# Routing weights transposed one expert pair later, the first group's reads prepared earlier, and VectorE's hid_lo taken ahead of its attention steps

## Chip, core and metric

The kernel runs on one core of one Trainium2 chip. The time is the device time of one execution in microseconds (us), the median of several. TensorE does the matrix products, ScalarE activations and rounding copies, VectorE and GpSimd elementwise work, SyncE issues the transfers.

## What is computed

The input `x` has 128 sequences of 64 time points and 7 channels. Per sequence and time step a depth-4 signature is built and projected to 128 values. Then comes one attention block within each sequence, and a mixture-of-experts layer with a shared part:

```python
def _L0_ffn_ref(x, w_gate, w1, w2, w3, w_sg, w_su, w_sd):
    ...
    scores = xf @ w_gate.T
    top_vals, top_idx = jax.lax.top_k(scores, TOP_K)
    expert_weights = jax.nn.softmax(top_vals, axis=-1)
    comb = jnp.zeros(scores.shape, xf.dtype).at[jnp.arange(T)[:, None], top_idx].set(expert_weights)
    x1 = jax.nn.silu(jnp.einsum('td,eid->tei', xf, w1))
    x3 = jnp.einsum('td,eid->tei', xf, w3)
    y = jnp.einsum('tei,eid->ted', x1 * x3, w2)
    routed = jnp.einsum('ted,te->td', y, comb)
    shared = jax.nn.silu(xf @ w_sg.T) * (xf @ w_su.T) @ w_sd.T
    return (routed + shared).reshape(orig_shape)
h = _L0_tok_ref(x, L0_tok_W, L0_tok_b)
h = h + _L0_attn_ref(_layernorm(h, axis=-1), L0_attn_Wq, L0_attn_Wk, L0_attn_Wv)
h = h + _L0_ffn_ref(_layernorm(h, axis=-1), ...)
```

There are 64 experts of inner width 64; each token uses six.

## The kernel before, in words

**Stage 1** (to about 472 us) walks over 63 time steps for all 128 sequences at once. GpSimd advances the signature, VectorE makes its last level and sums the products, TensorE transposes and projects. Each step's token rows `h_sb` (three ring slots) are stored by SyncE to `h_tokens` in DRAM.

**Stage 2** (the rest) takes 16 groups of 8 sequences (504 tokens). A group has an attention part for its four pairs of sequences, named by steps: `var1`, `rstd1`, `xn1` (first normalisation of `h_tok`), `pe_xnT`, `pe_pT`, `pe_score`, `sub`, `exp`, `pe_v`, `v`, `pe_out`, `h2`, `var2`, `rstd2`, `xn2`, `pe_x2T` (second normalisation and its transposes), `pe_gate`, `top`, `gsub`, `taken`, `gexp`, `comb` (routing weights), `pe_combT`, `combT` (their transposes and the copy out of PSUM). Then come 34 expert pairs q = 0 to 33 (0 and 1 are the shared part), 128 hidden rows each. The attention steps of group g+1 run inside the pair loop of group g; the table `RUN` says behind which pair each step stands. All engines' queues are written by hand, in this order.

Arithmetic is float32 in two rounded parts, high and low, so each product is three matmuls. Per pair q:

- TensorE (`up`, `down`): x1 by L1034, L1035, L1044, x3 by L1040, L1041, L1048, then the down product of pair q-4 by L1073, L1074, L1076. Nine matmuls of 504 columns. The first x3 matmul waits until the x3 slot's last user has its low part: `X3_SLOT` gives slot q % 4 up to pair 27, then 0, 1, 2, 0, 1, 2. So pair 31 waits for the low part of pair 28, pair 32 for 29, pair 19 for 15.
- ScalarE: `silu` of q (`sig`, L577), then `high_part` of q-1 (`hid_hi`, L583).
- GpSimd: `scale` of q (`scaled` = `sig` times the routing weights `cbb`, L454), both in SBUF.
- VectorE: `hidden` of q (x3 times `scaled`, in place in PSUM, L859), then any attention step that `RUN` puts there, then `low_part` of q-1 (`hid_lo`, L864), which reads PSUM.

Routing weights: `combT` is stored to DRAM (L334) and read back broadcast over 64 partitions in batches of four pairs, two transfers of 504 KB each (L345), into two `cbb` slots. For group 0 nothing can be read ahead, as its weights are made just before.

Between the stages group 0 runs its attention alone. Buffers of stage 2 lie on those of stage 1; `h_tok` comes first, on `ws_hi`, which TensorE reads to the end of stage 1. VectorE clears `h_tok`, `att`, `yT` and `score` then (L736 to L748), and SyncE reads group 0's rows once all stores have landed (L317).

Of the kernel before, what the change touches and what calls it, by code (L numbers as in the profile page):

```python
# [23 lines left out]
F32R = mybir.dt.float32r  # L24
# [4 lines left out]
P = 128  # L29
NB = 128  # L30
T = 63
C = 8
D = 128
# [49 lines left out]
def audio_tower(nc, x, tgrid, wt, bias, wq, wk, wvt, wgt, ffw, out):  # L83
# [6 lines left out]
    with ExitStack() as ctx:  # L90
        def sem(name):
            return ctx.enter_context(nc.semaphore(name))

        def sb(name, shape, dt=F32, scope=ctx):
            return scope.enter_context(nc.sbuf_tensor(name, shape, dt))
# [40 lines left out]
        s1.close()  # L136
        p1.close()

        h_tok = sb("h_tok", [P, PT, D])
        st = sb("st", [P, PT, 6])  # L140
# [5 lines left out]
        xn = sb("xn", [P, PT, D])  # L146
        xnT = sb("xnT", [P, PT, P])
        pT = sb("pT", [P, PT, P])
        att = sb("att", [P, PT, P])
        mx = sb("mx", [P, PT])  # L150
        sm = sb("sm", [P, PT])
        rs = sb("rs", [P, PT])
        v_sb = sb("v_sb", [P, PT, D])
        h2 = sb("h2", [P, PT, D])
        x2n = sb("x2n", [P, GT])
        h2_kept = sb("h2_kept", [P, PT, D])
        combT = sb("combT", [P, PT // 2, TT])
        score = sb("score", [P, PT, NE + 2])
        taken = sb("taken", [P, PT, NE + 2])
        top = sb("top", [P, PT, 8])  # L160
        ex = sb("ex", [P, PT, NE])
# [5 lines left out]
        x_hi = sb("x_hi", [P, GT], F32R)  # L167
        x_lo = sb("x_lo", [P, GT], F32R)
        cbb = sb("cbb", [P, 2, BATCH, GT])
        sig = sb("sig", [P, 2, GT])  # L170
        scaled = sb("scaled", [P, 2, GT])
        hid_hi = sb("hid_hi", [P, HID_SLOTS, GT], F32R)
        hid_lo = sb("hid_lo", [P, HID_SLOTS, GT], F32R)
        yT = sb("yT", [P, PT, 2, TP])
# [37 lines left out]
        s_pe = sem("s_pe")  # L212
        s_ac = sem("s_ac")
        s_zero = sem("s_zero")
        s_qk = sem("s_qk")
        s_xhi = sem("s_xhi")
        s_xlo = sem("s_xlo")
        s_comb = sem("s_comb")
        s_cbb = [sem("s_cbb0"), sem("s_cbb1")]
        s_x1 = sem("s_x1")  # L220
        s_x3 = sem("s_x3")
        s_y = sem("s_y")
# [33 lines left out]
        def _(sp):  # L256
# [44 lines left out]
            def store_h(i, j, t, last):  # L301
                sp.wait_ge(s_acc, (t + 1) * C)
                sp.dma_start(h_dram[:, t, :], h_sb[:, j, :]).then_inc(s_hst[j], 16)

            load_chunk(0)
            with sp.Fori(0, CHUNKS - 1) as i:
                for j in range(RING):
                    store_h(i, j, i * RING + j, False)
                load_chunk(i + 1)
            with sp.Fori(0, T // RING - CHUNKS + 1) as n:  # L310
                i = n + CHUNKS - 1
                for j in range(RING):
                    store_h(i, j, i * RING + j, False)

            def load_group(g):
                for b in range(2):
                    sp.dma_start(h_tok[b * TP:b * TP + T, :, :], h_load[g, b]).then_inc(s_load, 16)  # L317
# [5 lines left out]

            for j in range(RING):
                sp.wait_ge(s_hst[j], 16 * (T // RING))
            sp.wait_ge(s_zero, 1)
            load_group(0)
            sp.wait_ge(s_dv, DV["h2"])
            load_group(1)

# [5 lines left out]
            def load_batch(g, k, wait=True):  # L336

                if k == 0:
                    sp.wait_ge(s_comb, (g + 1) * 32)
                if wait:  # L340
                    sp.wait_ge(s_sc, g * (NQ - 2) + (k - 1) * BATCH)
                e = 2 * BATCH * k
                for b in range(2):
                    rows = comb_dram[g, e + b:e + 2 * BATCH:2, :]
                    sp.dma_start(cbb[b * NE:(b + 1) * NE, k % 2, :, :],  # L345
                                 rows.unsqueeze(0).to_broadcast([NE, BATCH, GT])).then_inc(s_cbb[k % 2], 16)

            def first_batches(g, wait):
                store_comb(g)
                load_batch(g, 0, wait)  # L350
                load_batch(g, 1, wait)
                load_batch(g, 2)

# [19 lines left out]
        def _(pool):  # L373
# [62 lines left out]
                    state(i, j, i * RING + j, False)  # L436


            pool.wait_ge(s_zero, 2)
# [7 lines left out]
            def scale(g, q):  # L447

                n = g * NQ + q
                k = (q - 2) // BATCH  # L450
                pool.wait_ge(s_silu, n + 1)
                pool.wait_ge(s_cbb[k % 2], 32 * (g * (NBATCH // 2) + k // 2 + 1))
# [169 lines left out]
        def _(dve):  # L622
# [110 lines left out]


            dve.wait_ge(s_u, HALVES * T)
            nc.vector.memset(h_tok[:], 0.0).then_inc(s_zero, 1)  # L736
            dve.wait_ge(s_acc, C * T)
            dve.wait_ge(s_clo, CHUNKS)
            dve.wait_ge(s_s3, T + 1)
            for j in range(RING):  # L740
                dve.wait_ge(s_hst[j], 16 * (T // RING))
            nc.vector.memset(att[:], 0.0)
            nc.vector.memset(yT[:], 0.0)
# [3 lines left out]
            nc.vector.memset(spare[:], 0.0).then_inc(s_out, 1)  # L747
            nc.vector.memset(score[:], SENTINEL).then_inc(s_zero, 1)  # L748
            dve.wait_ge(s_zero, 2)

            def ts(o, i, a, b, op0, op1):
                return nc.vector.tensor_scalar(o, i, a, b, op0, op1)
# [14 lines left out]
            def dve_step(g, name):  # L767
                base = g * N_DV
                if name == "var1":
                    dve.wait_ge(s_load, g * 32 + 32)  # L770
# [351 lines left out]

HI_LAG, LO_LAG = 1, 1
N_PRE = 10

DV = {}
_n = 0
for _name, _ops in (("var1", 8), ("xn1", 4), ("sub", 4), ("v", 4), ("h2", 1), ("var2", 8), ("xn2", 4),
# [39 lines left out]
```

## Time and profile before

| | us |
|---|---|
| median of 3 runs (1804.06 to 1806.17) | 1804.26 |
| the profiled execution, its own time | 1805.27 |
| its span, first to last instruction | 1803.5 |

| engine | busy us | share of the span |
|---|---|---|
| TensorE matmul | 1703.6 | 94% |
| VectorE | 1313.6 | 73% |
| GpSimd | 987.1 | 55% |
| ScalarE | 840.5 | 47% |

The profile cuts the span into 40 slices. TensorE is at nine tenths or more in all but four: the first, the last (eight tenths), and the two from 451 to 541 us, at six tenths, which hold the change of stages and the start of group 0. TensorE's granted clock rounds to full outside those two; short falls hide in that rounding. Each engine takes its instructions in order, so a wait holds all behind it.

### The profile page before, as it was taken

Reading aid. Unit: us, or ns where it says so; the run is one execution under the profiler, and the core shown is the slowest. Engines: PE = TensorE matmul, PEld = TensorE weight load, DVE = VectorE, ACT = ScalarE, POOL = GpSimd, SP = SyncE. Lnnn points to the kernel's source line nnn. Section 1 sums busy time; section 2 is a strip of 40 time slices with the busy share of each in tenths; the row PEclk is TensorE's granted clock in tenths of the full one; section 3 lists DMA queues with packets and bytes.
Section 4 is the critical chain, followed back from the end, with each engine's and each line's share of the span. In section 5 each row is a group of like instructions: output and inputs, shape, how many; then the busy total and the mean of one; then the engine's idle time right before and its main releaser. Section 6 shows DMA issues by size and latency. Waiting matters only on the chain.

```text
span 1803.5 us, 30227 instructions
## 1 busy us (share of the span) xinstructions
PE 1703.6 (94%) x7808; PEld 1387.6 (77%) x7808; DVE 1313.6 (73%) x2986; ACT 840.5 (47%) x1475; POOL 987.1 (55%) x1104
## 2 busy tenths in 40 slices
PE   5999999999669999999999999999999999999998
PEld 4888888888557877787877878787877878787787
DVE  7888887888447676777777676777767676777765
ACT  2111111111036565556656556556656655555654
POOL 6666666655135555555555555565555555555555
PEclk9999999999779999999999999999999999999999
DMA  3011000000035445545444545454544554454453
GB/s 93 28 29 37 27 29 27 27 10 9 12 84 116 107 102 116 118 107 112 115 110 101 121 102 116 104 122 104 120 100 100 120 116 109 97 125 108 107 116 83
DMA packets 104239, 157.14 MB, mean 87 GB/s; under 512 B 11060, under 2 KB 101428, under 8 KB 104216
## 3 DMA queue, kind: packets, MB, share of 16 engines
q1 hardware_dynamic: 104216, 156.87, 37.5%
q8 instruction: 10, 0.16, 0.0%
q14 instruction: 13, 0.11, 0.0%
HBM read 146.49 MB, written 10.32 MB: 87 GB/s over the span
## 4 chain that ended last, share of the span: by engine, by line
PE 65%; issue 17%; DVE 9%; POOL 5%; ACT 1%; DMA 1%; POOLq 0%; DVEq 0%; SPq 0%; ACTq 0%
PE u_ps L908 6%; PE u_ps L910 6%; PE u_ps L909 6%; POOL scaled L454 5%; PE x_ps L1034 4%; PE x_ps L1040 4%; PE x_ps L1035 4%; PE x_ps L1044 4%; PE y_ps L1076 4%; PE y_ps L1074 4%; PE x_ps L1041 4%; PE y_ps L1073 4%; PE x_ps L1048 4%; PE u_ps L930 3%; PE ta_ps L917 2%
## 5 line engine op out<-in xcount | busy, mean ns | idle before, releaser
L454 POOL TENSOR_TENSOR scaled<-sig,cbb 128x504 f32<-128x504 f32 x512 | 663.7, 1299 | 594.3 <-ACT sig L577 477.6
L859 DVE TENSOR_TENSOR x_ps<-x_ps,scaled 128x504 f32<-128x504 f32 x512 | 351.7, 687 | 355.0 <-POOL scaled L454 354.5
L577 ACT ACTIVATE sig<-x_ps 128x504 f32<-128x504 f32 x544 | 322.4, 593 | 285.9 <-PE x_ps L1044 207.6
L583 ACT ACTIVATE hid_hi<-x_ps 128x504 fp32r<-128x504 f32 x544 | 322.3, 592 | 226.8 <-DVE x_ps L859 204.4
L864 DVE TENSOR_TENSOR hid_lo<-x_ps,hid_hi 128x504 fp32r<-128x504 f32 x544 | 365.0, 671 | 0.5
L1040 PE MATMUL x_ps<-x_hi,w_hi 128*128 128x504 f32 x544 | 218.3, 401 | 21.0 <-DVE hid_lo L864 21.0
L1034 PE MATMUL x_ps<-x_hi,w_hi 128*128 128x504 f32 x544 | 233.7, 430 | 0.0
L1041 PE MATMUL x_ps<-x_hi,w_lo 128*128 128x504 f32 x544 | 215.4, 396 | 0.0
L1076 PE MATMUL y_ps<-hid_lo,w_hi 128*128 128x504 f32 x544 | 215.1, 395 | 0.2 <-DVE hid_lo L864 0.2
L1035 PE MATMUL x_ps<-x_hi,w_lo 128*128 128x504 f32 x544 | 215.3, 396 | 0.0
L1074 PE MATMUL y_ps<-hid_hi,w_lo 128*128 128x504 f32 x544 | 214.8, 395 | 0.0
L1073 PE MATMUL y_ps<-hid_hi,w_hi 128*128 128x504 f32 x544 | 214.7, 395 | 0.0
L1048 PE MATMUL x_ps<-x_lo,w_hi 128*128 128x504 f32 x544 | 214.4, 394 | 0.0
L1044 PE MATMUL x_ps<-x_lo,w_hi 128*128 128x504 f32 x544 | 213.9, 393 | 0.0
L488 ACT ACTIVATE at_hi<-ta_ps 128x512 fp32r<-128x512 f32 x63 | 37.8, 600 | 372.3 <-PE t_ps L919 372.3
L908 PE MATMUL u_ps<-ws_hi,at_hi 128*128 128x512 f32 x504 | 203.1, 403 | 4.7 <-DVE at_xy L693 4.7
L705 DVE SCALAR_TENSOR_TENSOR h_sb<-u_ps,slot,h_sb 128x128 f32<-128x128 f32 x504 | 176.5, 350 | 30.4 <-PE u_ps L930 14.0
L910 PE MATMUL u_ps<-ws_lo,at_hi 128*128 128x512 f32 x504 | 197.4, 392 | 0.0
L909 PE MATMUL u_ps<-ws_hi,at_lo 128*128 128x512 f32 x504 | 196.7, 390 | 0.0
L1040 PEld LDWEIGHTS x_ps<-x_hi,w_hi 128*128 128x128 f32 x544 | 103.6, 190 | 54.0 <-DVE hid_lo L864 31.4
L1034 PEld LDWEIGHTS x_ps<-x_hi,w_hi 128*128 128x128 f32 x544 | 104.3, 192 | 24.7 <-issue 4.7
L1044 PEld LDWEIGHTS x_ps<-x_lo,w_hi 128*128 128x128 f32 x544 | 103.7, 191 | 24.2
(123 smaller groups left out, 2438.9 us busy)
## 6 DMA issues: line engine op xcount, KB each, us to landing
cbb<-routing_weights SPq DMA_DIRECT2D x256, 504.0 KB, 6.2
chunk<-ffw SPq DMA_DIRECT2D x16, 408.0 KB, 3.3
h_tokens<-h_sb SPq DMA_DIRECT2D x63, 64.0 KB, 1.5
h_tok<-h_tokens SPq DMA_DIRECT2D x32, 126.0 KB
out<-y_sb SPq DMA_DIRECT2D x32, 126.0 KB
ws_raw<-wt SPq DMA_DIRECT2D x4, 512.0 KB, 4.8
routing_weights<-combT SPq DMA_DIRECT2D x32, 63.0 KB, 2.1
ws_raw<-wt SPq DMA_DIRECT2D x3, 256.0 KB
```

The source lines that it names most:

```text
L454: nc.gpsimd.tensor_tensor(scaled[:, q % 2, :], sig[:, q % 2, :], cbb[:, k % 2, (q - 2) % BATCH, :], ALU.mult).then_inc(s_sc, 1)
L577: nc.scalar.activation(sig[:, q % 2, :], x1_ps[:, q % 2, 0:GT], ACT.Silu).then_inc(s_silu, 1)
L583: nc.scalar.activation(hid_hi[:, k, :], x3_ps[:, X3_SLOT[q], 0:GT], ACT.Copy).then_inc(s_hi, 1)
L859: nc.vector.tensor_tensor(hid, hid, factor, ALU.mult).then_inc(s_h, 1)
L864: nc.vector.tensor_tensor(hid_lo[:, k, :], x3_ps[:, X3_SLOT[q], 0:GT], hid_hi[:, k, :].bitcast(F32), ALU.subtract).then_inc(s_lo, 1)
L908: nc.tensor.matmul(o, lhs_hi, rhs_hi, start=first, stop=False)
L909: nc.tensor.matmul(o, lhs_lo, rhs_hi, start=False, stop=False)
L910: return nc.tensor.matmul(o, lhs_hi, rhs_lo, start=False, stop=last)
L1034: nc.tensor.matmul(o, w(0, q, w_hi), x_hi[:], start=True, stop=False)
L1040: nc.tensor.matmul(o, w(1, q, w_hi), x_hi[:], start=True, stop=False)
L1041: nc.tensor.matmul(o, w(1, q, w_lo), x_hi[:], start=False, stop=False)
L1044: nc.tensor.matmul(x1_ps[:, q % 2, 0:GT], w(0, q, w_hi), x_lo[:], start=False, stop=True).then_inc(s_x1, 1)
```

## The change

Three parts. **(a)** `pe_combT` and `combT` move from behind pair 29 to behind pair 30. **(b)** VectorE does `low_part(q-1)` straight behind `hidden(q)`, ahead of the attention step. **(c)** For group 0, the stage-2 buffers are laid out anew (`h_tok`, `att`, `yT`, `score` now on `ws_raw`, free since the start), GpSimd clears those four behind its last stage-1 step, and SyncE reads `h_tok` in three portions: rows 0 to 59, 60 and 61, then row 62 of each sequence. Its first batch of routing weights is read in eight transfers of one pair each, with one semaphore per pair.

```diff
@@ SyncE
-            with sp.Fori(0, T // RING - CHUNKS + 1) as n:
+            with sp.Fori(0, T // RING - CHUNKS) as n:
...
+            def load_rows(rows):
+                sp.wait_ge(s_zero, 4)
+                for j in range(RING):
+                    sp.wait_ge(s_hst[j], 16 * len(range(j, rows.stop, RING)))
+                for b in range(2):
+                    sp.dma_start(h_tok[b * TP + rows.start:b * TP + rows.stop, :, :],
+                                 h_load[0, b, rows.start:rows.stop]).then_inc(s_load, 16)
+            load_rows(range(0, T - RING))
+            for j in range(RING):
+                store_h(T // RING - 1, j, T - RING + j, True)
+                if j == RING - 2:
+                    load_rows(range(T - RING, T - 1))
+            load_rows(range(T - 1, T))
...
-            load_group(0)
...
+            def first_pairs():
+                sp.wait_ge(s_comb, 32)
+                for i in range(BATCH):
+                    for b in range(2):
+                        sp.dma_start(cbb[b * NE:(b + 1) * NE, 0, i, :],
+                                     comb_dram[0, 2 * i + b:2 * i + b + 1, :].to_broadcast([NE, GT])).then_inc(s_first[i], 16)
@@ GpSimd
+            nc.gpsimd.memset(h_tok[:], 0.0).then_inc(s_zero, 1)
+            nc.gpsimd.memset(att[:], 0.0).then_inc(s_zero, 1)
+            nc.gpsimd.memset(score[:], SENTINEL).then_inc(s_zero, 1)
+            nc.gpsimd.memset(yT[:], 0.0).then_inc(s_zero, 1)
...
+                if isinstance(g, int) and g == 0 and k == 0:
+                    pool.wait_ge(s_first[q - 2], 32)
+                else:
+                    pool.wait_ge(s_cbb[k % 2], 32 * (g * (NBATCH // 2) + k // 2 + k % 2))
@@ VectorE
-            nc.vector.memset(h_tok[:], 0.0).then_inc(s_zero, 1)
...
+            dve.wait_ge(s_zero, 4)
+            dve.wait_ge(s_load, 16 * N_LOAD)
...
                     hidden(g, q)
+                    if q >= LO_LAG:
+                        low_part(g, q - LO_LAG)
+                    elif prev:
+                        low_part(g - 1, NQ - LO_LAG + q)
                     if attention:
                         for name in NAMES:
                             if q == RUN[name]:
                                 dve_step(g + 1, name)
-                    if q >= LO_LAG:
-                        low_part(g, q - LO_LAG)
-                    elif prev:
-                        low_part(g - 1, NQ - LO_LAG + q)
@@ the table RUN
-       "taken": 26, "gexp": 26, "comb": 27, "pe_combT": 29, "combT": 29}
+       "taken": 26, "gexp": 26, "comb": 27, "pe_combT": 30, "combT": 30}
```

VectorE's queue around the second normalisation of the next group (pair 22), before; L859 is `hidden`, L864 `low_part`:

```order
L859 TENSOR_TENSOR x_ps<-x_ps,scaled 128x504 [waits s_sc]
L762 REGISTER_ALU
L752 TENSOR_SCALAR xn<-h,mv,rstd 128x128 [waits s_rstd]
L752 TENSOR_SCALAR xn<-h,mv,rstd 128x128 x3
L864 TENSOR_TENSOR hid_lo<-x_ps,hid_hi 128x504 [waits s_hi]
```

The same place after (line numbers are the changed kernel's):

```order
L891 TENSOR_TENSOR x_ps<-x_ps,scaled 128x504 [waits s_sc]
L896 TENSOR_TENSOR hid_lo<-x_ps,hid_hi 128x504 [waits s_hi]
L794 REGISTER_ALU
L784 TENSOR_SCALAR xn<-h,mv,rstd 128x128 [waits s_rstd]
L784 TENSOR_SCALAR xn<-h,mv,rstd 128x128 x3
```

The low part stands ahead of the four normalising operations; the same exchange is made at every attention step on VectorE.

TensorE's queue behind the routing weights' transposes, before: the nine matmuls that follow them are pair 30's.

```order
L1076 MATMUL y_ps<-hid_lo,w_hi 128x504
L1018 REGISTER_ALU
L1020 MATMUL pa<-ident,comb 128x126 x2
L237 REGISTER_ALU
L1034 MATMUL x_ps<-x_hi,w_hi 128x504
```

After: pair 30's nine matmuls stand ahead of the transposes, and pair 31's follow.

```order
L1066 MATMUL x_ps<-x_hi,w_hi 128x504
L1067 MATMUL x_ps<-x_hi,w_lo 128x504
L1076 MATMUL x_ps<-x_lo,w_hi 128x504
L1072 MATMUL x_ps<-x_hi,w_hi 128x504
L1073 MATMUL x_ps<-x_hi,w_lo 128x504
L1080 MATMUL x_ps<-x_lo,w_hi 128x504
L1105 MATMUL y_ps<-hid_hi,w_hi 128x504
L1106 MATMUL y_ps<-hid_hi,w_lo 128x504
L1108 MATMUL y_ps<-hid_lo,w_hi 128x504
L1050 REGISTER_ALU
L1052 MATMUL pa<-ident,comb 128x126 x2
```

SyncE's queue between the stages, before:

```order
L317 DMA h_tok<-h_tokens 63x4x128 x4
L334 DMA routing_weights<-combT 128x1x126 x2
L345 DMA cbb<-routing_weights 64x4x504 x6
```

After:

```order
L323 DMA h_tok<-h_tokens 60x4x128 x2
L305 DMA h_tokens<-h_sb 128x128 x2
L323 DMA h_tok<-h_tokens 2x4x128 x2
L305 DMA h_tokens<-h_sb 128x128
L323 DMA h_tok<-h_tokens 1x4x128 x2
L335 DMA h_tok<-h_tokens 63x4x128 x2
L350 DMA routing_weights<-combT 128x1x126 x2
L369 DMA cbb<-routing_weights 64x504 x8
L361 DMA cbb<-routing_weights 64x4x504 x4
```

Most of group 0's rows are asked for ahead of the last three stores, and eight small transfers take the place of the first two of 504 KB.

## Rows read from the trace of the kernel before

**Rows 1.** Waits of TensorE, whole span: us in total, times, longest.

```profile
PE pa L1020 <- DVE comb L839: 32.0, 15, 2.1
PE x_ps L1040 <- DVE hid_lo L864: 21.0, 16, 9.6
```

**Rows 2.** Timeline (start, us, engine, line, [idle before]) where a group's routing weights end.

```profile
664.35 0.69 DVE L859 TENSOR_TENSOR x_ps<-x_ps,scaled 128x504 f32<-128x504 f32 x1 [1.24 <-POOL scaled L454]
...
666.23 1.25 POOL L454 TENSOR_TENSOR scaled<-sig,cbb 128x504 f32<-128x504 f32 x1 [0.67 <-ACT sig L577]
...
666.54 1.21 DVE L839 TENSOR_TENSOR comb<-mask,grs 126x256 f32<-126x256 f32 x1
...
667.81 0.43 PE L1020 MATMUL pa<-ident,comb 126*128 126x126 f32 x2 [2.14 <-DVE comb L839]
...
677.27 0.44 PE L1034 MATMUL x_ps<-x_hi,w_hi 128*128 128x504 f32 x1
```

**Rows 3.** TensorE in ten us behind the transposes: busy (matmuls), granted clock, DMA, GB/s.

```profile
586.70:596.70 10.00, 10.00 (x38) 0.83 0.34 84
667.80:677.80 10.00, 9.99 (x44) 1.00 0.35 80
...
1713.40:1723.40 10.00, 9.96 (x38) 0.83 0.41 100
```

**Rows 4.** Line L1020 in two windows (580:670, 660:750): durations, first and last start.

```profile
L1020 PE MATMUL pa<-ident,comb x4: 271/299/327, 586.7 to 668.0; 126*128 126x126 f32 x4
L1020 PE MATMUL pa<-ident,comb x4: 271/299/327, 667.8 to 747.6; 126*128 126x126 f32 x4
```

**Rows 5.** Timeline at pair 19, behind the step `v`.

```profile
720.87 0.49 PE L1040 MATMUL x_ps<-x_hi,w_hi 128*128 128x504 f32 x1 [0.75 <-DVE hid_lo L864]
```

**Rows 6.** Timeline at the first normalisation, pairs 9 to 11.

```profile
699.76 1.85 DVE L752 TENSOR_SCALAR xn<-h_tok,mv,rstd 128x128 f32<-128x128 f32 x4
...
701.36 1.42 POOL L454 TENSOR_TENSOR scaled<-sig,cbb 128x504 f32<-128x504 f32 x1 [0.60 <-ACT sig L577]
...
701.79 0.60 PE L983 MATMUL pa<-ident,xn 128*128 128x128 f32 x4
```

**Rows 7.** Line L752 from 701.1 to 701.35: min/median/max ns, first and last start.

```profile
L752 DVE TENSOR_SCALAR xn<-h_tok,mv,rstd x2: 337/338/339, 701.0 to 701.3; 128x128 f32<-128x128 f32 x2
```

**Rows 8.** Timeline at the second normalisation, pairs 22 to 24, and at `gsub`.

```profile
730.76 0.69 DVE L859 TENSOR_TENSOR x_ps<-x_ps,scaled 128x504 f32<-128x504 f32 x1 [0.93 <-POOL scaled L454]
...
731.36 1.83 DVE L752 TENSOR_SCALAR xn<-h,mv,rstd 128x128 f32<-128x128 f32 x4
...
731.49 0.59 ACT L583 ACTIVATE hid_hi<-x_ps 128x504 fp32r<-128x504 f32 x1 [0.50 <-DVE x_ps L859]
...
733.55 0.60 PE L983 MATMUL pa<-ident,xn 128*128 128x128 f32 x4
...
738.62 0.42 DVE L818 TENSOR_TENSOR ex<-score,top 126x256 f32<-126x256 f32 x1
...
738.70 1.51 POOL L454 TENSOR_TENSOR scaled<-sig,cbb 128x504 f32<-128x504 f32 x1 [1.36 <-ACT sig L577]
```

**Rows 9.** Timeline between the stages: group 0's rows and their first reader.

```profile
475.35 0.76 SPq L317 DMA_DIRECT2D h_tok<-h_tokens  x2
...
478.64 0.87 DVE L756 BATCH_NORM_STATS2 st<-h_tok 128x6 f32<-128x128 f32 x4 [1.85 <-DMA h_tok<-h_tokens]
```

**Rows 10.** Transfers, page part 6: issues, KB each, median us from issue to landing.

```profile
cbb<-routing_weights SPq DMA_DIRECT2D x256, 504.0 KB, 6.2
...
h_tokens<-h_sb SPq DMA_DIRECT2D x63, 64.0 KB, 1.5
```

**Rows 11.** Timeline at group 0's first batch of routing weights.

```profile
513.25 16.05 SPq L345 DMA_DIRECT2D cbb<-routing_weights  x6
...
522.28 2.46 POOL L454 TENSOR_TENSOR scaled<-sig,cbb 128x504 f32<-128x504 f32 x2 [22.71 <-DMA cbb<-routing_weights]
...
524.96 0.79 PE L1040 MATMUL x_ps<-x_hi,w_hi 128*128 128x504 f32 x1 [9.65 <-DVE hid_lo L864]
```

More of the change, by code:

```diff
@@ L137, in audio_tower @@
         p1.close()
+        x_hi = sb("x_hi", [P, GT], F32R)
+        x_lo = sb("x_lo", [P, GT], F32R)
+        cbb = sb("cbb", [P, 2, BATCH, GT])
+        sig = sb("sig", [P, 2, GT])
+        scaled = sb("scaled", [P, 2, GT])
+        xn = sb("xn", [P, PT, D])
+        xnT = sb("xnT", [P, PT, P])
+        pT = sb("pT", [P, PT, P])
+        v_sb = sb("v_sb", [P, PT, D])
+        h2 = sb("h2", [P, PT, D])
+        x2n = sb("x2n", [P, GT])
+        ex = sb("ex", [P, PT, NE])
         h_tok = sb("h_tok", [P, PT, D])
+        att = sb("att", [P, PT, P])
+        yT = sb("yT", [P, PT, 2, TP])
+        score = sb("score", [P, PT, NE + 2])
         st = sb("st", [P, PT, 6])
@@ L145, in audio_tower @@
         eps = sb("eps", [P, PT])
[L146 to L149, printed above, removed]
         mx = sb("mx", [P, PT])
@@ L152, in audio_tower @@
         rs = sb("rs", [P, PT])
-        v_sb = sb("v_sb", [P, PT, D])
-        h2 = sb("h2", [P, PT, D])
-        x2n = sb("x2n", [P, GT])
         h2_kept = sb("h2_kept", [P, PT, D])
         combT = sb("combT", [P, PT // 2, TT])
-        score = sb("score", [P, PT, NE + 2])
         taken = sb("taken", [P, PT, NE + 2])
         top = sb("top", [P, PT, 8])
-        ex = sb("ex", [P, PT, NE])
         mask = sb("mask", [P, PT, NE])
@@ L166, in audio_tower @@
         comb = sb("comb", [P, PT, NE])
[L167 to L171, printed above, removed]
         hid_hi = sb("hid_hi", [P, HID_SLOTS, GT], F32R)
         hid_lo = sb("hid_lo", [P, HID_SLOTS, GT], F32R)
-        yT = sb("yT", [P, PT, 2, TP])
         y_sb = sb("y_sb", [P, PT, D])
@@ L214, in audio_tower @@
         s_zero = sem("s_zero")
+        s_ready = sem("s_ready")
         s_qk = sem("s_qk")
@@ L219, in audio_tower @@
         s_cbb = [sem("s_cbb0"), sem("s_cbb1")]
+        s_first = [sem(f"s_first{k}") for k in range(BATCH)]
         s_x1 = sem("s_x1")
@@ L325, in _ @@
                 sp.wait_ge(s_hst[j], 16 * (T // RING))
-            sp.wait_ge(s_zero, 1)
-            load_group(0)
             sp.wait_ge(s_dv, DV["h2"])
@@ L346, in load_batch @@
                                  rows.unsqueeze(0).to_broadcast([NE, BATCH, GT])).then_inc(s_cbb[k % 2], 16)
+            def first_pairs():
[4 more added lines that the diff above has]
+                                     comb_dram[0, 2 * i + b:2 * i + b + 1, :].to_broadcast([NE, GT])).then_inc(s_first[i], 16)
             def first_batches(g, wait):
                 store_comb(g)
-                load_batch(g, 0, wait)
+                if wait:
+                    load_batch(g, 0, wait)
+                else:
+                    first_pairs()
                 load_batch(g, 1, wait)
@@ L436, in _ @@
                     state(i, j, i * RING + j, False)
-            pool.wait_ge(s_zero, 2)
+            nc.gpsimd.memset(h_tok[:], 0.0).then_inc(s_zero, 1)
+            nc.gpsimd.memset(att[:], 0.0).then_inc(s_zero, 1)
+            nc.gpsimd.memset(score[:], SENTINEL).then_inc(s_zero, 1)
+            nc.gpsimd.memset(yT[:], 0.0).then_inc(s_zero, 1)
+            pool.wait_ge(s_zero, 4)
+            pool.wait_ge(s_ready, 1)
             def inverse_std(g, norm):
@@ L451, in scale @@
                 pool.wait_ge(s_silu, n + 1)
-                pool.wait_ge(s_cbb[k % 2], 32 * (g * (NBATCH // 2) + k // 2 + 1))
+                if isinstance(g, int) and g == 0 and k == 0:
+                    pool.wait_ge(s_first[q - 2], 32)
+                else:
+                    pool.wait_ge(s_cbb[k % 2], 32 * (g * (NBATCH // 2) + k // 2 + k % 2))
                 after(pool, s_h, n - 1)
@@ L739, in _ @@
             dve.wait_ge(s_s3, T + 1)
[L740 to L743, printed above, removed]
             nc.vector.memset(mhalf[:], -0.5).then_inc(s_yc, 1)
             nc.vector.memset(eps[:], EPS).then_inc(s_fin, 1)
-            nc.vector.memset(spare[:], 0.0).then_inc(s_out, 1)
-            nc.vector.memset(score[:], SENTINEL).then_inc(s_zero, 1)
-            dve.wait_ge(s_zero, 2)
+            nc.vector.memset(rs[:], 0.0).then_inc(s_out, 1)
+            nc.vector.memset(spare[:], 0.0).then_inc(s_ready, 1)
+            dve.wait_ge(s_ready, 1)
+            dve.wait_ge(s_zero, 4)
+            dve.wait_ge(s_load, 16 * N_LOAD)
             def ts(o, i, a, b, op0, op1):
@@ L769, in dve_step @@
                 if name == "var1":
-                    dve.wait_ge(s_load, g * 32 + 32)
+                    dve.wait_ge(s_load, g * 32 + 16 * N_LOAD)
                     norm_stats(g, h_tok, True, DV["var1"] - 8)
@@ L1124 @@
 N_PRE = 10
+N_LOAD = 6
 DV = {}
```

## The prediction

> **What bounds the kernel now.** Stage 2 is bound by TensorE: 44 matmuls in 10 us at full clock [rows 3], so 0.228 us apart and 2.06 us for a pair's nine, while a GpSimd multiply takes 1.28 and VectorE's two operations of a pair start 0.60 apart, 1.2 us together [rows 8]. What can be won is TensorE's waits. I read them in this order. The list of its waits [rows 1] has 15 waits for `comb`, 2.1 each, and 16 for `hid_lo`, of which the longest, 9.6, is group 0's; the other fifteen are 0.75 each. The granted clock behind the `comb` wait [rows 3]: in 9 of 15 groups (586.7 is the first, 1713.4 the last) it is 0.83 on average over ten us, a fall from 2.4 to 1.2 GHz for a third of the stretch; in the other 6 it is 1.00. No other wait of the group loop is followed by one. From transposes to transposes a group with the fall takes 667.8 - 586.7 = 81.1 us and one without 747.5 - 667.8 = 79.7 [rows 4], so a fall costs 1.45. Then the two places where TensorE stands still outside the loop [rows 9, 11].
>
> **(a) The transposes, with `low_part` ahead of `comb`.** Per group, times of the group of [rows 2]. TensorE's last matmul of pair 29 ended at 665.67 (2.14 before 667.81), so the next could have gone in at 665.5. Pair 30 now fills 665.5 to 667.6; its first x3 matmul needs the low part of pair 26, which stood behind `comb` and now stands ahead of it, 0.60 behind `hidden`, from 664.95 to 665.6, so in time for 666.2. Does that make `comb` later? Its last operation was recorded from 666.54 to 667.75 because GpSimd's multiply held it up until 667.48; it ends 0.27 behind it. Started 0.15 later, it still waits for the same multiply and ends at the same time. So 0.25 us of the wait is left. What is late next: pair 31 now starts at 668.0, and its x3 slot is that of pair 28 (behind `comb`, from 667.67, VectorE has `hidden` 28, low part 27, `hidden` 29, low part 28, 0.60 apart; the last starts at 669.47 and ends at 670.1). TensorE would be there at 668.75, so a new wait of 1.4. Pair 32 waits about 0.1. Then the next group's first matmul (677.27) needs `x_hi`, which ScalarE makes behind the last `silu` and `hid_hi`, 0.6 earlier than now. So of 2.06 us gained, **0.60 is left per group**.
>
> With the longest wait at 1.4, in another place than the remaining 0.25, the falls of the clock should go: six waits of 2.1 passed without one, and none followed a shorter. That is **9 x 1.45 = 13.1 us**.
>
> **(b) `low_part` ahead of the other steps.** At pair 19 the wait ends with the low part of pair 15, which stood behind the step `v` [rows 5]. It moves ahead of `v`'s four operations: the wait of 0.75 and the restart behind it (an estimated 0.17, to 0.92) go: **0.92 per group**. But each attention step comes 0.60 later on VectorE, and the normalisations twice that, since `var` is late by 0.6, GpSimd's `rstd` with it, the multiply behind `rstd` too, and `hidden` behind that; then `low_part` stands ahead of `xn`. So `xn` starts 1.19 behind `hidden`, not 0.60. TensorE's transposes of it had almost no slack: `xn` ended 701.61 for 701.79, and 733.19 for 733.55 [rows 6, 8]. Some of the 1.2 comes back, as the four operations took 1.85 only because a multiply held the first back, and take 1.1 when free.
>
> First normalisation: `hidden` 0.60 later than now, at 699.76, `xn` 700.95 to 702.04, the transposes at 702.2, **0.40 lost**. Second: TensorE comes 0.92 earlier, at 732.63, and `xn` would end at 733.16: **0.68 lost**.
>
> But a multiply can get between the four. In [rows 8], `ex` and the multiply overlap: the multiply, asked for behind it, took 1.51 where others take 1.29. It began in earnest about 0.12 before `ex`'s recorded end. Two neighbouring operations of `xn` start 0.25 apart and last 0.337 [rows 7]: the next starts 0.08 before the end of the one ahead, 0.04 after the pair of engines is free. A multiply that is already waiting then goes first, and the fourth `xn` comes 1.0 later. When does it wait? Now the multiply comes at 701.36, behind the fourth's start, and loses (1.42) [rows 6]. Afterwards, with `hid_hi` 0.73 behind `hidden` [rows 8], then `sig` (0.59 long, and by estimate 0.5 behind `hid_hi`, as ScalarE's operations overlap by some 0.1), the multiply asks about 1.89 behind `hidden`; the third `xn` starts at 1.70 and frees at 1.93, the fourth starts at 1.97. So at the second normalisation the multiply should get in: not 0.68 but **1.67 lost**. At the first, ScalarE's copy follows less closely, the multiply asks at an estimated 1.96, a tie; I take it that VectorE keeps its turn. Bounds of each: 0.4 or 0.7, and 1.4 or 1.7.
>
> On this the Trainium skill has a rule, page "SBUF — State Buffer", section "SBUF: two separate sides": VectorE's two-port or two-input operations and GpSimd take one port pair in turn, whoever starts first holding it for a whole instruction. By that rule, the trace agrees for single operations [rows 6, 8]; no row shows a multiply waiting between two VectorE operations.
>
> Per group then: -0.60 + 0.40 - 0.92 + 1.67 = +0.55, times 15: **+8.3 us**. The low parts read PSUM and are not held up. SyncE stores `combT` some 0.6 later and the reader of its broadcast comes 0.6 sooner; the two pairs of the shared part, which need no weights, 4.1 us, cover that, and without them it would cost up to 1.2 per group.
>
> **(c) Between the stages.** GpSimd's four clears come behind its last step, with VectorE's and TensorE's last three steps still to go, on memory free since the start: nothing, and if they ran into the reads of `h_tok`, what VectorE's four cost now. The last store lands at 475.35, as before, and what then is read is one row per sequence, not 63. Now 126 KB twice take 3.3 us from issue to VectorE's start [rows 9]. The nearest row of a small transfer is the store of 64 KB, 1.5 us [rows 10]; with the second's issue, half of 0.76, that is 1.9. Between 1.9 and 3.3, and nearer to the first: **1.0 us** gained, bounds 0 to 1.4.
>
> **First batch.** The two transfers of 504 KB and the next batch share the queue; the multiply starts 9.0 us after the first issue [rows 11]. A first pair is 252 KB. The nearest row is h_tok's 252 KB, 3.3 us [rows 9], so 516.5. If all eight come in together, they are the two of 504 KB, which elsewhere land 6.2 after issue [rows 10], the second issued 0.7 later: 520.2. Nearer to the lower: 517.3, **5.0 us** gained, bounds 2.1 to 5.8. The matmul at 524.96 moves with it, and the pairs after it follow, if their data come at least as fast as TensorE's 2.06 us per pair. The Trainium skill's "DMA: Bandwidth & Descriptors", section "Rules for kernel authors", speaks against cutting: transfers to two partition halves share all engines, and one large transfer is better. By that rule this part would end at its lower bound, 2.1.
>
> **Sum.** 1805.3 (the profiled run's own time) - 13.1 - 1.0 - 5.0 + 8.3 = 1794.5. The median is 1.0 below the profiled run: **1793.5**.
>
> **Rivals.**
> 1. *VectorE keeps its turn at both normalisations.* Per group -0.60 + 0.40 - 0.92 + 0.68 = -0.44, -6.6 in all: **1778.5**. For it: 0.04 us decide it. Against: a request that stands is served first, if the one case of a pair of engines is typical.
> 2. *The multiply gets in at both.* Here the change ends on the other side. The mechanism: the fourth `xn` of either normalisation waits for a whole GpSimd multiply while TensorE waits for the transposes. +0.55 + 1.0 = +1.55 per group, +23.2 in all: **1808.5**. It decides from 1.28 us per group, where it eats the 19.1 of the other parts. For it: the first normalisation's tie is within 0.03 us. It would be worse if the new waits of 1.7 bring the clock down.
> 3. *The clock still falls*, the new waits of 1.4 or 1.7 sufficing: up to 13 us back, **1806**. Against: six of 2.1 passed.
> 4. *The change doesn't do what it says*: the eight transfers interleave and land together, and the broadcast of later groups comes late. 2.9 us more: **1796.5**.
>
> **Chances.** Forecast 0.36 (with the mirror case, only the first lost, of the same price), rival 1 0.30, rival 2 0.19, rival 3 0.08, rival 4 0.07. The forecast's own range is 1787 to 1800, by (c)'s bounds and 0.3 us per group. The range over the cases is 1775 to 1810. A measurement of this kernel tells about 0.2%, 3.6 us, from no change: faster 0.72 (the forecast all but its upper end, rivals 1 and 4, a part of 3), same 0.12, slower 0.16.
>
> **What would show it.** Right: no wait for `comb` over 0.4; 15 waits of about 1.4 at L1040's place for `hid_lo`; none at pair 19; new waits at the `xn` transposes of 0.4 and 1.7, with a second operation of `xn` about 1.3 us long there; the clock at 1.00 behind every `comb`; group period near 80.2. Rival 1: no such long operation, and a period of 79.2. Rival 2: two of them, 81.2. Wrong from the start: a `comb` that ends later than 0.3 us behind the multiply, since then pair 31's wait grows with it.

## The result and the profile after

| | before | after |
|---|---|---|
| median of 12 runs each, us | 1804.51 (1803.13 to 1806.17) | 1810.31 (1808.20 to 1811.96) |
| the profiled execution, its own time | 1805.27 | 1811.28 |
| its span | 1803.5 | 1809.5 |
| transposes of the routing weights, group to group | 80.48 | 81.11 |

The changed kernel takes 1.0029 times as long, 95% interval 1.0021 to 1.0038. The forecast was 1793.5 and its range ended at 1810: the change went the other way, by rival 2, whose 1808.5 is 1.8 off. The last row is the start of the transposes in group 14 less that in group 0, divided by 14; it is called the period below. Attention steps are counted here, and below, by the group in whose pair loop they run: those in group 0 prepare group 1.

The waits of TensorE over the whole span (us in total, times, longest), of the kernel after, against [rows 1]:

```profile
PE pa L1015 <- DVE xn L784: 55.7, 32, 7.8
PE x_ps L1072 <- DVE hid_lo L896: 24.6, 16, 6.1
...
PE pa L1052 <- DVE comb L871: 0.9, 2, 0.7
```

The wait for `comb` is gone: 32.0 us before, 0.9 now. The wait for `hid_lo` has changed places: the longest, 6.1, is group 0's, and the other 15 are 1.2 each, (24.6 - 6.1) / 15, at pair 31. What is new stands in the first row: 32 waits for `xn`, two of them ahead of the pair loops, as before, and 30 inside. The same view of the kernel after, from 660 to 741 us, has one group of it:

```profile
PE pa L1015 <- DVE xn L784: 2.8, 2, 1.6
PE x_ps L1072 <- DVE hid_lo L896: 1.2, 1, 1.2
```

So 1.2 at the first normalisation and 1.6 at the second, and none at pair 19, where [rows 5] had 0.75. The timeline of the kernel after at the first normalisation (start, us, engine, line, idle before it), against [rows 6]:

```profile
698.97 0.69 DVE L891 TENSOR_TENSOR x_ps<-x_ps,scaled 128x504 f32<-128x504 f32 x1 [1.49 <-POOL scaled L489]
699.57 0.67 DVE L896 TENSOR_TENSOR hid_lo<-x_ps,hid_hi 128x504 fp32r<-128x504 f32 x1
700.16 2.12 DVE L784 TENSOR_SCALAR xn<-h_tok,mv,rstd 128x128 f32<-128x128 f32 x4
...
700.26 0.58 ACT L612 ACTIVATE sig<-x_ps 128x504 f32<-128x504 f32 x1
...
700.93 1.27 POOL L489 TENSOR_TENSOR scaled<-sig,cbb 128x504 f32<-128x504 f32 x1 [0.74 <-ACT sig L612]
...
702.34 0.66 PE L1015 MATMUL pa<-ident,xn 128*128 128x128 f32 x4 [1.20 <-DVE xn L784]
```

And line L784 alone in the kernel after, at the first and at the second normalisation (shortest/median/longest in ns, first and last start):

```profile
L784 DVE TENSOR_SCALAR xn<-h_tok,mv,rstd x4: 336/339/1355, 700.2 to 700.9; 128x128 f32<-128x128 f32 x4
L784 DVE TENSOR_SCALAR xn<-h,mv,rstd x4: 338/340/1267, 732.7 to 733.5; 128x128 f32<-128x128 f32 x4
```

The four operations start about 0.25 apart. Three take 0.34. The fourth takes 1.355, so by the end of the run at 702.28 it began at 700.92, and GpSimd's multiply runs from 700.93 to 702.20. At the second normalisation it is the same: 1.267, with the multiply from 733.42 and the fourth from 733.51. The multiply was served ahead of the fourth at both. At the first the two recorded starts are 0.01 apart and order nothing; it is the lengths that say so, as the multiply took its usual 1.27 and the fourth grew by 1.0. The same view taken group by group has a fourth operation of 1.33 to 1.36 us at the first normalisation and of 1.27 to 1.31 at the second in all 15 pair loops.

The clock, in ten us behind the transposes of the kernel after (busy and matmuls, granted clock, DMA, GB/s), against [rows 3]:

```profile
586.60:596.60 10.00, 8.73 (x37) 1.00 0.32 77
667.80:677.80 10.00, 8.77 (x38) 1.00 0.28 70
1722.20:1732.20 10.00, 8.77 (x38) 1.00 0.37 87
```

All 15 groups have 1.00 there; before, 9 had 0.83. TensorE is busy for less of the stretch, 8.8 of 10, since the wait at pair 31 lies in it. One fall is left in the pair loops, in group 0, behind the first normalisation there, where TensorE waited 1.92 for `xn` until 538.51:

```profile
535.00:545.00 10.00, 8.09 (x30) 0.83 0.45 103
545.00:555.00 10.00, 10.00 (x54) 1.00 0.46 105
```

The head of stage 2 in the kernel after, against [rows 9, 11]:

```profile
474.85 1.30 SPq L323 DMA_DIRECT2D h_tok<-h_tokens  x2
...
477.53 0.87 DVE L788 BATCH_NORM_STATS2 st<-h_tok 128x6 f32<-128x128 f32 x4 [4.09 <-DMA h_tok<-h_tokens]
...
519.94 0.79 PE L1072 MATMUL x_ps<-x_hi,w_hi 128*128 128x504 f32 x1 [6.14 <-DVE hid_lo L896]
```

VectorE starts 1.1 earlier than before (477.53 against 478.64), 0.3 of it because stage 1 itself ended earlier in this execution (VectorE's last `h_sb` operations start at 471.67, before at 471.99). The first waiting matmul starts 5.0 earlier (519.94 against 524.96). Yet the transposes of group 0 start at 586.6, and before at 586.7 [rows 4]: by then all is given back, at batch 1, at the two normalisations in group 0's loop and by the fall (the experiments below put sizes on them). From there 14 periods at +0.63 make 8.8; the tail behind the last transposes is 2.7 shorter. -0.1 + 8.8 - 2.7 = 6.0, the difference of the spans.

### The profile page after: what moved, and what is told of

It reads as the page before. It is cut to its first block, busy times and chain, and to the rows that moved or that the text cites. A ratio compares the mean times of both kernels' runs of the same rounds, so it can differ in the third digit from the quotient of the medians.

```text
span 1809.5 us, 30248 instructions
## 1 busy us (share of the span) xinstructions
PE 1693.2 (94%) x7808; PEld 1376.2 (76%) x7808; DVE 1323.0 (73%) x2983; ACT 832.3 (46%) x1475; POOL 981.1 (54%) x1108
## 4 chain that ended last, share of the span: by engine, by line
PE 57%; issue 19%; DVE 13%; POOL 7%; DMA 2%; ACT 1%; POOLq 1%; SPq 0%; DVEq 0%; ACTq 0%
POOL scaled L489 6%; PE u_ps L940 6%; PE u_ps L942 6%; PE u_ps L941 6%; DVE hid_lo L896 4%; PE x_ps L1072 4%; PE x_ps L1066 3%; PE x_ps L1076 3%; PE x_ps L1067 3%; PE x_ps L1080 3%; PE x_ps L1073 3%; PE y_ps L1108 3%; PE y_ps L1106 3%; PE y_ps L1105 3%; PE u_ps L962 3%
## 5 line engine op out<-in xcount | busy, mean ns | idle before, releaser
L489 POOL TENSOR_TENSOR scaled<-sig,cbb 128x504 f32<-128x504 f32 x512 | 656.2, 1288 | 582.3 <-ACT sig L612 447.2
L1072 PE MATMUL x_ps<-x_hi,w_hi 128*128 128x504 f32 x544 | 217.3, 399 | 24.6 <-DVE hid_lo L896 24.6
L1066 PE MATMUL x_ps<-x_hi,w_hi 128*128 128x504 f32 x544 | 230.2, 423 | 0.0
L1067 PE MATMUL x_ps<-x_hi,w_lo 128*128 128x504 f32 x544 | 212.7, 391 | 0.0
L1073 PE MATMUL x_ps<-x_hi,w_lo 128*128 128x504 f32 x544 | 212.5, 391 | 0.0
L1108 PEld LDWEIGHTS y_ps<-hid_lo,w_hi 128*128 128x128 f32 x544 | 102.6, 189 | 23.1 <-DVE hid_lo L896 0.9
```

Of the source, the lines that this page charges most:

```text
L1066: nc.tensor.matmul(o, w(0, q, w_hi), x_hi[:], start=True, stop=False)
L1072: nc.tensor.matmul(o, w(1, q, w_hi), x_hi[:], start=True, stop=False)
L1108: nc.tensor.matmul(o, w(2, q, w_hi), hid_lo[:, k, :], start=False, stop=q == NQ - 1).then_inc(s_y, 1)
```

## The experiments

The theory: the loss is the multiply's turn inside `xn`, 1.0 us for each normalisation, and the other terms hold. The rivals: `xn` is late by VectorE's longer queue alone, and the long operation only stands in a wait that is there anyway; or parts (a) and (c) do not bring what was reckoned. All were timed in five rounds against the kernel before. Its median was 1804.97 beside four of them (held at both, `low_part` ahead at `comb` only, transposes at pair 30, (c) alone), 1804.57 beside the last row and 1805.40 beside the others; the first row is the comparison above, against 1804.51.

| kernel | median us | ratio to before, 95% | period us | waits for `xn`, us |
|---|---|---|---|---|
| after | 1810.31 | 1.0029 (1.0021 to 1.0038) | 81.11 | 55.7 |
| GpSimd held at both normalisations | 1780.44 | 0.9863 (0.9848 to 0.9877) | 79.19 | 27.5 |
| held at the first only | 1795.95 | 0.9945 (0.9932 to 0.9959) | 80.14 | 41.4 |
| (a) and (c), `low_part` ahead at `comb` only | 1777.51 | 0.9848 (0.9835 to 0.9861) | 79.01 | 13.1 |
| transposes at pair 30 and (c), `low_part` behind | 1798.95 | 0.9967 (0.9955 to 0.9979) | 80.42 | 12.6 |
| (c) alone | 1800.75 | 0.9975 (0.9965 to 0.9984) | 80.52 | 12.7 |
| (b) alone | 1826.83 | 1.0120 (1.0105 to 1.0136) | 81.84 | 52.1 |
| `low_part` ahead at `comb` and `v` | 1762.77 | 0.9764 (0.9750 to 0.9777) | 77.96 | 12.6 |
| first batch in halves | 1778.75 | 0.9851 (0.9838 to 0.9865) | 79.02 | 12.7 |
| held, `low_part` behind at `var` and `xn` | 1762.53 | 0.9768 (0.9755 to 0.9782) | 77.96 | 13.1 |

**GpSimd held at both normalisations.** The changed kernel, and in GpSimd's `scale`, for pairs 11 and 24 of a group with attention:

```diff
                 pool.wait_ge(s_silu, n + 1)
+                if guard and q == RUN["xn1"] + 2:
+                    pool.wait_ge(s_dv, (g + 1) * N_DV + DV["xn1"])
+                if guard and q == RUN["xn2"] + 2:
+                    pool.wait_ge(s_dv, (g + 1) * N_DV + DV["xn2"])
...
-                        scale(g, q)
+                        scale(g, q, attention)
```

> The changed kernel with one wait added: GpSimd starts the multiply of pairs 11 and 24 only when VectorE has finished the normalisation xn1 or xn2. Theory (a multiply gets in between the four operations of either normalisation, and the fourth comes 1.0 us later each time): 2 x 1.0 x 15 = 30 us less than the changed kernel, 1810.3 - 30 = 1780; four operations of xn in 1.1 us instead of 2.1, TensorE's waits for its transposes 55.7 -> about 26 us, no other wait longer by more than 0.3 us per group. Rival (xn is late because low_part and the later chain stand ahead of it; the multiply only moves the same wait): the waits for xn stay above 45 us, and the time within 0.2%, 1807 to 1813. Second rival (the held multiply makes hid_hi and the next silu late, and TensorE waits there instead): xn's four in 1.1 us, but a new wait of about 1 us per normalisation, 1805 to 1812.

1780.44, against the theory's 1780. The four operations at the first normalisation of this kernel:

```profile
L788 DVE TENSOR_SCALAR xn<-h_tok,mv,rstd x4: 338/340/341, 694.1 to 694.9; 128x128 f32<-128x128 f32 x4
```

None is long here, nor at any normalisation in the pair loops of this kernel (at most 0.347), and the waits for `xn` fall by 28.2 us while the time falls by 29.9. The rival of lateness alone falls. The held multiply costs nothing that shows: no wait of TensorE for anything else is longer than in the changed kernel.

**Held at the first only.** The same with the two lines of `xn2` left out.

> The changed kernel with GpSimd's wait for xn1 alone: its multiply of pair 11 starts only when VectorE has finished the first normalisation, that of pair 24 goes as it comes. This makes true the one step that the prediction assumed and the changed kernel's trace shows false. Theory (each normalisation costs 1.0 us per group by itself, 15 groups): 1810.3 - 15 = 1795.3, group period 81.11 - 1.0 = 80.1, TensorE's waits for xn about 41 us. Rival (the wait only moves on to the second normalisation, since TensorE comes there 1.0 earlier): above 1805, the waits for xn still above 50.

1795.95: the first normalisation is worth 14.4 us (1810.31 - 1795.95) and the second 15.5 (1795.95 - 1780.44), or 0.97 and 0.95 in the period. In group 0 each takes more: its transposes start at 586.6 in the changed kernel, at 584.6 here and at 582.5 with both held. The fall of the clock in group 0 is gone here, which is part of the first step; what makes the second step larger in group 0 is not shown. In this kernel the first normalisation has no long operation, and the second has, as the prediction had assumed of the change itself:

```profile
L786 DVE TENSOR_SCALAR xn<-h_tok,mv,rstd x4: 340/343/344, 697.1 to 697.9; 128x128 f32<-128x128 f32 x4
L786 DVE TENSOR_SCALAR xn<-h,mv,rstd x4: 338/340/1303, 728.7 to 729.5; 128x128 f32<-128x128 f32 x4
```

**(a) and (c), with `low_part` ahead at `comb` alone.** From the changed kernel:

```diff
                     hidden(g, q)
-                    if q >= LO_LAG:
-                        low_part(g, q - LO_LAG)
-                    elif prev:
-                        low_part(g - 1, NQ - LO_LAG + q)
+                    early = attention and q == RUN["comb"]
+                    if early:
+                        low_part(g, q - LO_LAG)
                     if attention:
...
+                    if early:
+                        pass
+                    elif q >= LO_LAG:
+                        low_part(g, q - LO_LAG)
+                    elif prev:
+                        low_part(g - 1, NQ - LO_LAG + q)
```

> The changed kernel with low_part ahead of the attention step at comb alone, behind the others as before: parts (a) and (c) without (b). Theory, by the terms of the prediction: 1804.5 - 13.1 (falls of the clock) - 9.0 (0.60 per group) - 6.0 = 1776.4, period of a group 79.0, clock 1.00 behind every comb, waits for xn 13 us, pair 19's wait of 0.75 back. Rival (what the changed kernel lost was not in (b)'s normalisations but spread over the group): above 1795.

1777.51 against 1776.4. The clock is 1.00 in all 15 groups, and against (c) alone it is 23.2 us, where the prediction's (a) was 13.1 + 9.0 = 22.1. The six groups of (c) alone that have no fall take 79.75 and the others 81.10, so by these two kernels (a) is 15 x (79.75 - 79.01) = 11.1 and nine falls of 1.35, which make 12.1. This kernel's timeline at the transposes:

```profile
661.99 0.43 PE L1057 MATMUL pa<-ident,comb 126*128 126x126 f32 x2 [0.18 <-DVE comb L871]
664.35 0.49 PE L1077 MATMUL x_ps<-x_hi,w_hi 128*128 128x504 f32 x1 [1.24 <-DVE hid_lo L896]
```

0.18 is left of the wait for `comb` (forecast 0.25) and pair 31's new wait is 1.24 (forecast 1.4).

**Transposes at pair 30, `low_part` behind the steps.** From the changed kernel, `pairs` is as it was before.

> The changed kernel with low_part back behind the attention steps; transposes of the routing weights at pair 30 and the part between the stages stay. Theory: the waits for xn go back to 13 us in all, and the wait for comb becomes a wait of the same place for the low part of pair 26, which again stands behind comb: 2.0 to 2.3 us once per group, so the falls of the clock are back in about 9 groups: 1804.5 - 6 (between the stages and first batch) = 1798.5. Rival (the falls come from the wait standing right at the transposes, not from its length): no falls, 1798.5 - 13 = 1785.

1798.95 against 1798.5. The one-pair move by itself gives 1.8 us over (c) alone by the medians, but the single runs of the two overlap (1797.73 to 1801.08 against 1798.43 to 1801.43), so that it gives anything is not clear. The wait of 2.1 only goes from the transposes to pair 30's own x3, and the clock falls in 9 groups as before. This kernel's rows at pair 30, and two windows from 2 us ahead of the first transposes in a group:

```profile
663.42 0.49 PE L1072 MATMUL x_ps<-x_hi,w_hi 128*128 128x504 f32 x1 [2.08 <-DVE hid_lo L896]
```

```profile
582.10:596.10 14.00, 13.80 (x54) 0.88 0.43 103
662.90:676.90 14.00, 13.48 (x59) 1.00 0.49 110
```

So the fall does not belong to the transposes: it comes behind a wait of that length on another operand too.

**(c) alone.** `pairs` and both numbers of `RUN` as before.

```diff
-       "taken": 26, "gexp": 26, "comb": 27, "pe_combT": 30, "combT": 30}
+       "taken": 26, "gexp": 26, "comb": 27, "pe_combT": 29, "combT": 29}
```

> The part between the stages and the first batch alone: transposes at pair 29 and low_part behind the steps, as before. Theory, by the traces of both kernels: 1.0 to 1.1 us less between the stages (h_tok) and 5.0 less at the first batch, less what batch 1 gives back at pair 6 (its wait, 4.1 us of GpSimd, some of it covered): 1804.5 - 6 = 1798.5. Rival (batch 1's lateness gives all of it back, since eight issues of 0.63 us stand ahead of it): 1802 to 1804. Clock falls as before, in about 9 groups.

4.2 us less than before, by the interval 2.9 to 6.3; the 6.0 reckoned lies at its end. The trace says where the rest is. This kernel's GpSimd at the first pairs:

```profile
516.27 2.62 POOL L489 TENSOR_TENSOR scaled<-sig,cbb 128x504 f32<-128x504 f32 x2 [17.64 <-DMA cbb<-routing_weights]
519.49 2.65 POOL L489 TENSOR_TENSOR scaled<-sig,cbb 128x504 f32<-128x504 f32 x2 [0.60 <-ACT sig L612]
526.63 2.54 POOL L489 TENSOR_TENSOR scaled<-sig,cbb 128x504 f32<-128x504 f32 x2 [4.49 <-DMA cbb<-routing_weights]
```

The first multiply is 6.0 earlier than before (516.27 against 522.28), but the fifth waits 4.49 for batch 1. The transposes of group 0 start at 581.9 against 586.7, so 4.8 of the 6.0 are kept up to there. What the 6.0 themselves are worth is less sure than one trace suggests. From the first issue of the batch to the first multiply the kernel before takes 9.0 us in its trace, but the kernel with (b) alone, whose first batch is read in the same way, takes 7.5 (512.94 to 520.47).

**(b) alone.** The kernel before, with `low_part` ahead of all steps.

> The kernel before with low_part ahead of all attention steps and nothing else: part (b) alone. Theory, from the runs with and without (b): a period of 81.11 in the changed kernel against 79.01 with low_part ahead at comb alone, 2.1 us per group lost: 80.48 + 2.1 = 82.6, so 1804.5 + 15 x 2.1 = 1836; the falls of the clock behind comb stay in about 9 groups, and the waits for xn are 50 us or more. Rival (a late TensorE has slack for comb: the loss in the normalisations is paid back by a shorter wait there): 1815 to 1825, with shorter waits for comb and fewer falls.

1826.83, between theory and rival, and neither's reasoning was whole. The waits for `comb` stayed (32.5 us in 15), so the rival is wrong. But only 2 of 15 groups have a fall of the clock, where the kernel before has 9. The first and third of these windows (14 us, from 2 ahead of the transposes) are as 13 are, the middle one is one of the two:

```profile
992.30:1006.30 14.00, 12.00 (x53) 1.00 0.42 99
1073.90:1087.90 14.00, 11.97 (x46) 0.88 0.37 83
1157.00:1171.00 14.00, 12.02 (x53) 1.00 0.42 100
```

Groups without a fall take 81.65 here and 79.65 before: 2.0 lost per group, 30 in all, as expected (2.1). The seven falls that are missing give back 7 x 1.45 = 10.1. 1805.4 + 30 - 10.1 = 1825.3.

**`low_part` ahead at `comb` and `v`.** As the kernel with it at `comb` alone, and `early` also at `RUN["v"]`.

> The kernel with low_part ahead at comb alone, and now ahead at the step v too, so that pair 19's wait of 0.75 goes while var and xn are left where they were. Theory (0.92 comes free at pair 19, but the transposes of the second normalisation had 0.36 us of slack, and the rest becomes a wait there): 0.36 x 15 = 5 less than 1777.5, so 1772, with 15 new waits for xn of about 0.5. Rival 1 (v, now 0.6 later, makes out and the second normalisation late): 1777 to 1786. Rival 2 (the new waits at xn are paid twice, with the restart): 1777.5, no change.

1762.77, 14.7 less than with `comb` alone and 9 better than the theory. No wait for `xn` came up outside group 0 (12.6 in 2), and the period fell by 1.05, a little more than pair 19's wait with its restart (0.75 + 0.17 reckoned). My expectation was wrong to hold the second `xn` where it was: its chain (`out`, `h2`, `var`) begins with TensorE's own steps behind pair 19, so it moves earlier with TensorE. The two traces bear this out: counted from the group's transposes, `h2` starts at 56.1 us in both, although `v` is 0.5 later, and the second `xn` starts at 62.4 where it was 63.0 and ends 0.95 earlier.

**First batch in halves.** The kernel with `low_part` ahead at `comb` alone, and:

```diff
-                for i in range(BATCH):
+                for i in range(0, BATCH, 2):
                     for b in range(2):
-                        sp.dma_start(cbb[b * NE:(b + 1) * NE, 0, i, :],
-                                     comb_dram[0, 2 * i + b:2 * i + b + 1, :].to_broadcast([NE, GT])).then_inc(s_first[i], 16)
+                        rows = comb_dram[0, 2 * i + b:2 * i + 4:2, :]
+                        sp.dma_start(cbb[b * NE:(b + 1) * NE, 0, i:i + 2, :],
+                                     rows.unsqueeze(0).to_broadcast([NE, 2, GT])).then_inc(s_first[i], 16)
...
-                    pool.wait_ge(s_first[q - 2], 32)
+                    pool.wait_ge(s_first[(q - 2) // 2 * 2], 32)
```

> The kernel with low_part ahead at comb alone, with the first batch read as two transfers of two pairs per half (four issues) instead of four of one pair (eight issues of 0.63 us). Theory (batch 1 came late by its place behind eight issues, and GpSimd waited 4.7 us for it at pair 6): batch 1 is issued 2.5 earlier and the first pair lands up to 1 us later: 1777.5 - 1.5 to 2.5 = 1775.5. Rival (what counts is when the bytes come, not the issues: batch 1 lands when the first batch's 1 MB is through): no change, 1777.5, and the first multiply 1 us later.

1778.75, 1.2 more than 1777.51, not less; by the ratios to the kernel before, which was itself 0.4 slower beside this one, 0.5 more. SyncE's queue and GpSimd in this kernel:

```profile
513.63 2.64 SPq L370 DMA_DIRECT2D cbb<-routing_weights  x4
516.31 9.32 SPq L361 DMA_DIRECT2D cbb<-routing_weights  x4
```

```profile
518.61 2.46 POOL L490 TENSOR_TENSOR scaled<-sig,cbb 128x504 f32<-128x504 f32 x2 [19.68 <-DMA cbb<-routing_weights]
521.83 2.52 POOL L490 TENSOR_TENSOR scaled<-sig,cbb 128x504 f32<-128x504 f32 x2 [0.77 <-ACT sig L613]
526.14 1.29 POOL L490 TENSOR_TENSOR scaled<-sig,cbb 128x504 f32<-128x504 f32 x1 [1.79 <-ACT sig L613]
```

Batch 1 is issued 2.4 earlier (516.31 against 518.68 with eight issues) and the fifth multiply no longer waits for it, but the first pair lands 1.3 later (the first multiply at 518.61 against 517.25, the first issue at 513.63 in both). The theory's gain fell away. In the profiled executions the transposes of group 0 start 0.3 later (583.3 against 583.0) and the period is the same. How much of the 1.2 is the first pair and how much is noise between two kernels 0.07% apart, the runs don't tell.

**Held, with `low_part` behind at `var` and `xn` only.** The kernel with GpSimd held at both, and `early` at `sub`, `v`, `h2`, `top`, `gsub`, `taken` and `comb`: all of VectorE's steps but `var1`, `xn1`, `var2`, `xn2`.

> The changed kernel with low_part put back behind the four steps var1, xn1, var2 and xn2 only, ahead at all others, and with GpSimd's waits for both normalisations. Theory (what (b) costs without the multiply is the lateness of var and xn alone, 27.5 us of waits for xn where 13 are left without (b); the other steps cost nothing by having low_part ahead): the waits for xn fall to 13 us, the period from 79.19 to that of the kernel with low_part ahead at v and comb, 77.96, so 1762 to 1764. Rival (low_part ahead at sub, h2, top, gsub and taken makes the later chain late too): a period above 78.5, 1770 or more, with waits for comb or xn that are new.

1762.53, the same as with `low_part` ahead at `comb` and `v` (1762.77). The waits for `xn` are back at 13.1: what (b) costs beside the multiply's turn is its place ahead of these four steps, and at the others it is free. These two kernels are the fastest, 2.4% under the kernel before; they differ by less than their runs do, and the one without holds is the simpler.

## Why the prediction was wrong

**The step that failed** is the one on the first normalisation, "the multiply asks at an estimated 1.96, a tie; I take it that VectorE keeps its turn". The estimate of the time was right: `hidden` started at 698.97 and the multiply at 700.93, which is 1.96. The third operation ended at about 701.0 and the fourth is recorded from 700.92, so the recorded starts are a tie too. The multiply was served first, in all 15 pair loops, and the fourth `xn` took 1.33 to 1.36 us instead of 0.34. With that one step made true by the hold, the kernel took 1795.95, 2.4 from the forecast. So 14.4 of the 16.8 us are this tie. Even odds, or rather less than that for VectorE, would have been due: the prediction's own reading, that a waiting request is served first, spoke for GpSimd there too (by its figures the third `xn` frees the pair of engines at 1.93, the multiply asks at 1.96 and the fourth at 1.97), and I had taken the favourable side of a gap of 0.03 us that 15 groups repeat.

**The other steps, one by one.**
- (a), the residual wait for `comb`, 0.25: 0.18 where (a) stands without (b). Pair 31's wait, 1.4: 1.24. Net 0.60 per group: 0.74, the groups of (c) alone without a fall less those with `low_part` ahead at `comb` (79.75 - 79.01).
- The falls of the clock, 13.1 us: the nine behind the transposes are gone, with new waits of up to 1.6 in groups 1 to 14. That (a) does it is shown by the kernel without (b). But the prediction took the length of the wait to decide, and with (b) alone seven of the nine are gone as well while the wait is 2.2, so how much of it is due to each part in the changed kernel is open. Rival 3 came once, in group 0, behind the wait of 1.92.
- (b), pair 19: 0.92 forecast, 1.05 measured with `low_part` ahead at `v`.
- (b) without any multiply in between, -0.92 + 0.40 + 0.68 = +0.16 per group: measured 79.19 - 79.01 = +0.18. The two waits for `xn` are then 0.20 and 0.7 in the group from 660 us on, where losses of 0.40 and 0.68 were forecast.
- (b), the multiply's turn at the second normalisation, 1.0 more: 1.03 (15.5 / 15). At the first, forecast none: 0.96 (14.4 / 15), group 0's fall of the clock in it.
- (c), between the stages, 1.0: VectorE starts 1.0 earlier where (c) stands alone (477.66 against 478.64), but 0.2 of it is stage 1, which ended earlier in that execution (471.80 against 471.99), so 0.8.
- (c), the first batch, 5.0: from its first issue to the first multiply 9.0 before, 3.6 in (c) alone (512.70 to 516.27) and 3.7 in the changed kernel (513.59 to 517.27). The first waiting matmul, which both terms move, was to come 6.0 earlier: 6.0 in (c) alone (518.94), but 5.0 in the changed kernel, where VectorE's first reader is 36.1 us ahead of the first issue and not 34.6. Why is not shown; the executions of the other kernels with (c) lie between 35.0 and 36.1. The condition "if their data come at least as fast" did not hold, and about 1.2 went at batch 1, whose issue stands behind eight of 0.63 us each (5.01 us for x8). I had counted the second issue at half of 0.76 [rows 9], 0.38; the two of `h_tok` take 0.65 each as well. The part gave 4.2 in all, not 6.0. With (b) alone the uncut batch took 7.5 and not 9.0, so part of the difference may be that the 9.0 of one trace was a long one.
- The page "DMA: Bandwidth & Descriptors" of the Trainium skill, section "Rules for kernel authors", spoke against cutting; by that rule the prediction would have given the first batch 2.1. The time to the first multiply fell by 5.4, or by 3.9 against the 7.5 of (b) alone, and coarser pieces were not faster here. Its cost shows behind it, in batch 1.

Rival 2 had the mechanism, the place and the price: a period of 81.2 against 81.11. That its total came within 1.8 is in part luck, as (c) fell short by 1.8 and the fall in group 0 stood in no term. It was given 0.19 where the tie deserved about half of the case in which the second is lost.

## What to carry to other kernels

Where a run of short VectorE operations and a longer GpSimd operation hold each other up, as here, the price of delay is a step, not a slope: reckon when the other engine will ask and, if that is within the run, charge its whole duration or order the two by a wait (here a wait worth 30 us). Before an operation is put ahead of others in a queue, list the steps that TensorE waits for with no slack; put it ahead only at the others (here `comb` and `v`, 1762.8 us, against all, 1810.3). And of a tie that a loop repeats, give both sides the same chance.

## What the runs showed of the hardware

- A GpSimd multiply of 1.27 us got in between the third and the fourth of four VectorE operations that stood back to back in the queue, and the fourth was recorded as running for 1.355 us instead of 0.34. The Trainium skill's page "SBUF — State Buffer", section "SBUF: two separate sides", has the shared port pair as a lock that is held for a whole instruction; the trace agrees, and adds that neighbouring operations of one engine do not keep it between them: a gap of an estimated 0.04 us [rows 7, 8] was enough, at both places and in all 15 pair loops.
- A wait of TensorE of one length is followed by a fall of its clock in one kernel and not in another: behind a wait of 2.1 or 2.2 us for `comb`, 9 of 15 groups fell before the change and 2 of 15 with (b) alone, which has two more waits, 2.6 us together, in each group. Behind the waits of 1.15 to 1.6 in groups 1 to 14 none fell, in any kernel; behind group 0's 1.92 one did. Why fewer fall with (b) was not tried.
- Small broadcasts cost SyncE's queue 0.63 us each, of 126 KB, and four of 252 KB 0.66 each: the issue is about the same, so a queue is filled by their number.
